# Inverse roots of two layer normalizations: fifteen VectorE steps with three iterations, or nine GpSimd steps with a power and one iteration

## The chip, the cores and the metric

The kernel runs on one core of one Trainium2 chip. The metric is device time in microseconds (us), the median of several executions. Engines are called as the profile calls them: PE is TensorE, DVE is VectorE, ACT is ScalarE, POOL is GpSimd, SP is SyncE, which only issues transfers here.

## What is computed

Sixteen batches of 384 tokens with 256 features pass one transformer block. The first 256 tokens of a batch come from a state-space convolution kernel, the last 128 are embedding rows. Cut to what matters here:

```
def _layernorm(x, axis=-1, eps=1e-05):
    m = jnp.mean(x, axis=axis, keepdims=True)
    v = jnp.var(x, axis=axis, keepdims=True)
    return (x - m) / jnp.sqrt(v + eps)
...
    h = jnp.concatenate([h, _L0_txt_ref(x_txt, L0_txt_W, L0_txt_b)], axis=1)
    h = h + _L0_attn_ref(_layernorm(h, axis=-1), ...)   # 16 heads of 16
    h = h + _L0_ffn_ref(_layernorm(h, axis=-1), ...)    # 16 experts, top 2, and a shared one
    return h
```

## The kernel before

A batch is 384 tokens, three tiles of 128 rows. After a first stage that builds the convolution kernels (to about 160 us), a loop written out in full runs periods n = -2 to 16. A full period has 48 turns. In turn k, PE computes a score tile of batch n+1 for its maximum (L1393, read by DVE at L1169) and a score tile of batch n for the exponential (L1406, read by ACT at L783); there are three banks for the first kind and two for the second. Every fourth turn PE multiplies by the values (L1417). The tables `PE_AT`, `ACT_AT` and `DVE_AT` say behind which turn each engine does which stage of some other batch: projections of batch n+2, output projection, second normalization, router and shared expert of batch n-1, first normalization of batch n+3. Each engine works through its list strictly in order, so a late instruction holds everything behind it on that engine. Two banks (`BM`) pass all the stages from PE to their readers.

The stages that matter here, by turn:

- Turn 16, DVE `moments`: the statistics (L985, L988) of `h1` of batch n-1, and the first three instructions of its root. Turns 17 to 21: ten more, two in a turn; turn 22: the last two, which write `shift` and `factor` (L1013, L1014). Among them, DVE turns k0, k1 of batch n+2 (L1023, L1024, turns 17 and 18) and combines them (L1032, L1033, turn 19). PE's `v01` (L1325, turn 18) waits for the bank that k0 was read from.
- ACT: `upper2` (L743, turn 20) and `upper3` (L747, turn 22; it waits for POOL's first `low` instruction), and in turns 23 to 25 `xn2` (L761), which applies `factor` and `shift` to the three tiles.
- PE turns 26 and 27: the transposes of `xn2`; turn 29: the router's product; turn 33: `rank`.
- Turn 26 and 27, DVE: the text bias (L1047), then the statistics of `gbuf` of batch n+3 and three instructions of its root; turns 35 to 40: the other twelve. ACT applies the result in turns 43 to 45 (L766). Turns 30 and 31 are the router's part on DVE: L1093 to L1103, then `chosen`: L1106, L1107, L1109, L1112; turn 33 is `ffn0` (L1134), turn 34 `rank` (L1116 on).
- POOL has no table but a list for a period: `low(n+2, 0)`, `low(n+2, 1)` (two subtractions each, L633 and L635, that split q and k into pieces), `residual(n+3)` (L643), `scatter(n-1)` (twelve indirect transfers), `gather(n+5)`.

A root on DVE: v + eps; -v/2 and the bits shifted right; the magic constant minus them; three times y = y * (1.5 - v y y / 2) in three instructions each; then shift and factor. That is fifteen instructions on tiles of 128 x 3, each after a wait on the one it needs. The mean and the variance of both normalizations lie in one tile, `mv`, the temporaries of both in `nwt`. Behind the loop come the routed experts' tiles (to about 1495 us) and the mixing of the results; the change touches neither.

Of the kernel before, what the change touches and what calls it, by code (L numbers as in the profile page):

```python
# [6 lines left out]
P = 128  # L7
NB = 16
# [5 lines left out]
TT = T // P  # L14
# [4 lines left out]
EPS = 1e-5  # L19
# [2 lines left out]
ROUND = 12582912.0  # L22
LN2_HI, LN2_LO = 0.693359375, -2.12194440e-4
EXP_TERMS = 7
MAGIC = 1597463007.0
LA = 4
LB = D // LA
HC = 32
# [17 lines left out]
POST_STEPS = 23  # L46


OUT_STEPS = 3 + 19 + 6 + 2 + 2
LN_STEPS = 19 + 1  # L50

# [36 lines left out]
def build(nc, x, x_txt, log_dt, inv_A_real, A_imag, B_ri, txt_W, txt_b, w_qkv, w_out, b_out,  # L88
          router_w, router_bias, up_proj, gate_proj, down_proj, sh_gate, sh_up, sh_down,
          rope_tables, identity, prefix, expert_rows, home_rows, spare_rows, zero_rows, out):  # L90
    f32, f32r, bf16, i32, u32 = (mybir.dt.float32, mybir.dt.float32r, mybir.dt.bfloat16, mybir.dt.int32,
                                 mybir.dt.uint32)
    ALU, ACT, AX = mybir.AluOpType, mybir.ActivationFunctionType, mybir.AxisListType
    V, S, PE, G = nc.vector, nc.scalar, nc.tensor, nc.gpsimd

    ctx = ExitStack()
    with ctx:
        def sb(name, shape, dt=f32):
            return ctx.enter_context(nc.sbuf_tensor(name, shape, dt))

        def sem(name):
            return ctx.enter_context(nc.semaphore(name))
# [33 lines left out]
        gbuf = [sb(f"gbuf{n}", [P, TT, D]) for n in range(2)]  # L136
# [5 lines left out]
        h1 = sb("h1", [P, TT, D])  # L142
# [13 lines left out]
        pos = sb("pos", [P, SLOTS], u32)  # L156
        lg = sb("lg", [P, TT, NE])
        bst = sb("bst", [P, TT, 6])
        mv = sb("mv", [P, TT, 2])
        nwt = sb("nwt", [P, 4, TT])  # L160
        factor, shift = sb("factor", [P, TT]), sb("shift", [P, TT])
        factor1, shift1 = sb("factor1", [P, TT]), sb("shift1", [P, TT])
        ident_b = sb("ident_b", [P, P], bf16)
# [76 lines left out]
        def high(a):  # L240

            return a.bitcast(bf16)[..., 1::2]
# [13 lines left out]
        presets = sem("presets")  # L256
# [7 lines left out]
        xn_ready = sem("xn_ready")  # L264
# [8 lines left out]
        upper = sem("upper")  # L273
        lower = sem("lower")
        stat1_ready = sem("stat1_ready")
        hres_ready = sem("hres_ready")
        text_added = sem("text_added")
        mx_in = [sem(f"mx_in{n}") for n in range(2)]
        stat_ready = sem("stat_ready")
# [47 lines left out]
                  26: ["M0"], 27: ["xn2T0"], 28: ["xn2T1"], 31: ["tanh0"], 35: ["tanh1"], 42: ["store"],  # L327
                  43: ["xn-0"], 44: ["xn-1"], 45: ["xn-2"]}
        DVE_AT = {0: ["pieces1"], 4: ["norm0"], 5: ["norm1"], 6: ["norm2"], 8: ["q0"], 9: ["q1"], 10: ["turned0"],
                  14: ["proj01"], 15: ["proj2"], 16: ["moments"], 17: ["k0", "root"], 18: ["k1", "root"],  # L330
                  19: ["turned1", "root"], 20: ["root"], 21: ["root"], 22: ["root_end"], 24: ["pieces0"],
                  26: ["rows_add"], 27: ["rows_bn"], 30: ["router"], 31: ["chosen"], 33: ["ffn0"], 34: ["rank"],
                  35: ["rows_root"], 36: ["rows_root"], 37: ["ffn1", "rows_root"], 38: ["rows_root"],
                  39: ["rows_root"], 40: ["rows_end"], 41: ["down01", "down2"]}

        def owner(n, name):

# [278 lines left out]
        def _(pool):  # L616
            pool.wait_ge(s_ids, 16)

            def gather(b):

                if b >= 2:
                    pool.wait_ge(xn_ready, TT * (b - 1))
                    pool.wait_ge(hres_ready, b - 1)
                pool.indirect_dma_start(gbuf[b % 2][:, 2, :], None, txt_W[:, :],
                                        bass.IndirectOffsetOnAxis(ap=ids[:, b:b + 1], axis=0)).then_inc(text_in[b % 2], 16)

            def low(b, s):

                pool.wait_ge(rope_done, 4 * b + 2 * s + 2)
                if b:  # L630
                    pool.wait_ge(upper, 4 * (b - 1) + 2 * s + 2)
                    pool.wait_ge(qk_out, 64 * b)
                G.tensor_tensor(R1[:, s, :, :], RC[:, s, :, :], high(RC[:, s, :, :]), ALU.subtract).then_inc(lower, 1)  # L633
                pool.wait_ge(lower, 4 * b + 2 * s + 1)
                G.tensor_tensor(TQ[:, s, :, 2, :], R1[:, s, :, :], high(R1[:, s, :, :]), ALU.subtract).then_inc(lower, 1)  # L635

            def residual(b):
# [26 lines left out]
            for n in range(3):  # L664
                G.memset(VP[n][:, :, :, DH].rearrange("p t h -> p (t h)"), 1.0).then_inc(pads, 1)
                G.memset(VP[n][:, :, :, DH + 1:32].rearrange("p t h w -> p (t h) w"), 0.0).then_inc(pads, 1)
            pool.wait_ge(s_const, 16 * 14)
            residual(0)
            gather(2)

            def period(n):
                if n + 2 < NB:
                    low(n + 2, 0)
                    low(n + 2, 1)
                if n + 3 < NB:
                    residual(n + 3)
                if n >= 1:
                    scatter(n - 1)
                if n + 5 < NB:
                    gather(n + 5)  # L680
# [176 lines left out]
        def _(dve):  # L857
# [116 lines left out]
            V.memset(nwt[:, :, :], 0.0).then_inc(presets, 1)  # L974
            dve.wait_ge(presets, 5)

            ln = Steps(dve, d_ln, LN_STEPS)
            ou = Steps(dve, d_out, OUT_STEPS)

            v, y, hv, t_ = (nwt[:, n, :] for n in range(4))  # L980

            def moments(step, src):

                for t in range(TT):
                    step.add(V.bn_stats(bst[:, t, :], src[:, t, :]))  # L985
                step.done()
                for t in range(TT):
                    step.add(V.bn_aggr(mv[:, t, :], bst[:, t, :]))  # L988
                step.done()

            def root(step, k):

                step.done()
                if k == 0:
                    step.add(V.tensor_scalar(v, mv[:, :, 1], EPS, None, ALU.add))
                elif k == 1:
                    step.add(V.tensor_scalar(hv, v, -0.5, None, ALU.mult))
                    step.add(V.tensor_scalar(t_.bitcast(i32), v.bitcast(i32), 1, None, ALU.logical_shift_right))  # L1000
                elif k == 2:
                    step.add(V.tensor_scalar(y.bitcast(i32), t_.bitcast(i32), -1.0, MAGIC, ALU.mult, ALU.add))
                elif k % 3 == 0:
                    step.add(V.tensor_tensor(t_, y, y, ALU.mult))
                elif k % 3 == 1:
                    step.add(V.tensor_tensor(t_, t_, hv, ALU.mult))
                else:
                    step.add(V.scalar_tensor_tensor(y, t_, 1.5, y, ALU.add, ALU.mult))

            def scaled(step, fac, shf, ready):  # L1010

                step.done()
                V.scalar_tensor_tensor(shf[:], mv[:, :, 0], -1.0, y, ALU.mult, ALU.mult).then_inc(ready, 1)  # L1013
                V.tensor_copy(fac[:], y).then_inc(ready, 1)  # L1014

            def turn(b, name):

# [17 lines left out]
            def stage(b, name):  # L1035
# [12 lines left out]
                    dve.sem_inc(text_added, 1)  # L1048
                elif kind == "rows_bn":
                    dve.wait_ge(rows_in[b % 2], 32 * (b // 2 + 1))  # L1050
                    moments(ln, gbuf[b % 2])
                    root(ln, 0)
                    root(ln, 1)
                elif kind == "rows_root":
                    for k in range(2):
                        root(ln, self_k[0])
                        self_k[0] += 1
                elif kind == "rows_end":
                    scaled(ln, factor1, shift1, stat1_ready)
                    ln.end()  # L1060
                elif kind in ("norm0", "norm1", "norm2"):
                    t = int(kind[-1])
# [16 lines left out]
                        .then_inc(read_sem(b, kind), 1)  # L1079
                elif kind == "moments":  # L1080
                    wait_read(dve, b, "proj01", "proj2")
                    moments(ou, h1)
                    root(ou, 0)
                    root(ou, 1)
                elif kind == "root":
                    for k in range(2):
                        root(ou, self_k[1])
                        self_k[1] += 1
                elif kind == "root_end":
                    scaled(ou, factor, shift, stat_ready)  # L1090
# [176 lines left out]
        def _(pe):  # L1267
# [114 lines left out]
            pe.wait_ge(presets, 5)  # L1382
            pe.wait_ge(ones_in, 32)

            def for_max(b, i):
# [189 lines left out]
```

## Time and profile before

| | |
|---|---|
| median of 3 runs | 1551.75 us (1550.31 to 1555.77) |
| the profiled execution's own time | 1547.48 us |
| span of its profile | 1545.6 us |
| mean granted TensorE clock | 0.909 of full speed |
| busy: PE, DVE, ACT, POOL | 74%, 68%, 42%, 30% of the span |

The span runs from the first to the last instruction; the profiled execution's own time has 1.9 us around it. The profiled execution lies 4.3 us below the median of the runs. In a row, the time in square brackets is the idle time of the engine just before the instruction, with what ended it. A matmul row gives a modelled end.

### The profile page before, as it was taken

To read this page: it belongs to the slowest core of one execution; us is meant where nothing else is said; L and a number is where in the kernel's file an instruction comes from. 1 tells how busy PE (TensorE), PEld (TensorE's weight loads), DVE (VectorE), ACT (ScalarE), POOL (GpSimd) and SP (SyncE) were. 2 spreads that over 40 slices of the span, in tenths; PEclk is the share of its full clock that TensorE was granted. 3 is DMA by queue.
4 is the path that set the end of the run, shared out by engine and by line. 5 is a ranking of instruction groups with operands and counts; after the bars stand their busy time and mean duration, and the time that the engine had idled before them with its cause. 6 is when DMAs were issued, how large, how long until landed. Compare 5 with 4: busy or idle time off the path is not lost. (4 is left out here: it accounts for less than half of the span.)

```text
span 1545.6 us, 24292 instructions
## 1 busy us (share of the span) xinstructions
PE 1136.1 (74%) x7076; PEld 646.5 (42%) x7077; DVE 1050.4 (68%) x2956; ACT 648.1 (42%) x1548; POOL 465.4 (30%) x459
## 2 busy tenths in 40 slices
PE   0224478888988988889889888898948558888840
PEld 0224223344444444444444444444424346666630
DVE  8997586787787787777877877777723424444448
ACT  0011215555545555655555555555526123333310
POOL 0000312142423323414323233133122326565630
PEclk9957668999999999999999999999969779999985
DMA  6001343323423423343234234252281235555559
GB/s 218 28 28 49 88 105 86 78 80 87 93 77 83 92 74 88 84 89 94 80 73 97 76 81 97 69 83 78 36 185 37 70 86 156 147 163 150 160 191 381
DMA packets 123757, 159.21 MB, mean 103 GB/s; under 512 B 48967, under 2 KB 100311, under 8 KB 122071
## 3 DMA queue, kind: packets, MB, share of 16 engines
q1 hardware_dynamic: 91702, 98.07, 25.7%
q0 software_dynamic: 16128, 35.72, 7.5%
q10 hardware_dynamic: 15824, 24.17, 5.2%
q8 instruction: 50, 0.82, 0.3%
q14 instruction: 53, 0.43, 0.1%
HBM read 92.13 MB, written 67.62 MB: 103 GB/s over the span
## 5 line engine op out<-in xcount | busy, mean ns | idle before, releaser
L1169 DVE TENSOR_REDUCE mx<-bank 128x1 f32<-128x384 f32 x768 | 409.1, 553 | 192.2 <-PE bank L1393 183.9
L783 ACT ACTIVATE EX<-bank 128x384 f32<-128x384 f32 x768 | 370.9, 493 | 399.1 <-PE bank L1406 379.1
L1393 PE MATMUL bank<-KO,QO 96*128 96x384 bf16 x768 | 264.7, 347 | 42.8 <-DVE mx L1169 33.3
L1406 PE MATMUL bank<-QO,KO 99*128 99x384 bf16 x768 | 257.6, 337 | 37.8 <-ACT EX L783 35.0
L653 POOL DMA_INDIRECT x_d<-xn,pos x96 | 93.5, 974 | 272.6 <-DVE pos L1125 248.3
L1417 PE MATMUL bank<-EX,VP 128*32 128x384 f32 x1536 | 172.6, 522 | 0.8 <-ACT EX L783 0.8
L1482 PE MATMUL bank<-moe_arena 128*128 x448 | 120.6, 392 | 39.3 <-ACT moe_arena L838 24.9
L1393 PEld LDWEIGHTS bank<-KO,QO 96*128 96x128 bf16 x768 | 76.4, 100 | 170.1 <-DVE mx L1169 87.7
L633 POOL TENSOR_TENSOR R<-RC 128x768 f32<-128x768 f32 x32 | 47.0, 1468 | 332.6 <-DVE RC L1033 332.6
L691 POOL DMA_INDIRECT y_d<-moe_arena,xm x112 | 109.6, 979 | 117.2 <-DVE moe_arena L1245 83.3
L1235 DVE SCALAR_TENSOR_TENSOR moe_arena<-moe_arena,bank 128x128 f32<-128x128 f32 x112 | 32.2, 288 | 147.2 <-ACT moe_arena L842 147.2
L1406 PEld LDWEIGHTS bank<-QO,KO 99*128 99x128 bf16 x768 | 75.9, 99 | 120.4 <-ACT EX L783 66.8
L1284 PE MATMUL bank<-ssm_arena 64*64 64x64 f32 x1024 | 39.3, 250 | 114.5 <-DVEq L963 114.5
L656 POOL DMA_INDIRECT home_d<-homes,pos x96 | 93.0, 968 | 29.3 <-issue 29.3
L1319 PE MATMUL bank<-xnT,wqkv 128*128 128x384 f32 x256 | 99.1, 515 | 1.2 <-ACT xnT L723 1.2
L1482 PEld LDWEIGHTS bank<-moe_arena 128*128 128x128 f32 x448 | 77.6, 193 | 52.5 <-issue 45.9
L1284 PEld LDWEIGHTS bank<-ssm_arena 64*64 64x64 f32 x1024 | 38.8, 162 | 114.6 <-issue 58.3
L842 ACT ACTIVATE moe_arena<-bank 128x128 f32<-128x128 f32 x112 | 31.1, 278 | 104.8 <-PE bank L1482 104.8
L1499 PE MATMUL bank<-moe_arena 128*128 x224 | 67.6, 384 | 0.0
L838 ACT COPY moe_arena<-bank 128x256 f32<-128x256 f32 x112 | 41.7, 373 | 56.0 <-PE bank L1461 55.8
L1300 PE MATMUL bank<-ident,xn 128*128 128x128 f32 x192 | 35.1, 298 | 38.5 <-ACT xn L766 21.3
L1319 PEld LDWEIGHTS bank<-xnT,wqkv 128*128 128x128 f32 x256 | 47.8, 199 | 32.2 <-issue 5.4
(190 smaller groups left out, 1881.3 us busy)
## 6 DMA issues: line engine op xcount, KB each, us to landing
qk_d<-TQ SPq DMA_DIRECT2D x64, 288.0 KB, 2.8
moe_arena<-x_d SPq DMA_DIRECT2D x112, 128.0 KB
QO<-qk_d SPq DMA_DIRECT2D x64, 192.0 KB
KO<-qk_d SPq DMA_DIRECT2D x64, 192.0 KB
moe_arena<-y_d SPq DMA_DIRECT2D x12, 1024.0 KB, 7.6
QO<-qk_d SPq DMA_DIRECT2D x64, 96.0 KB
KO<-qk_d SPq DMA_DIRECT2D x64, 96.0 KB
h_d<-h ACTq DMA_DIRECT2D x16, 384.0 KB
```

The source lines that it names most:

```text
L653: pool.indirect_dma_start(x_d[:, :], bass.IndirectOffsetOnAxis(ap=pos[:, j:j + 1], axis=0), xn2[:, j // TOPK, :], None).then_inc(x_scat, 16)
L656: pool.indirect_dma_start(home_d[:, :], bass.IndirectOffsetOnAxis(ap=pos[:, j:j + 1], axis=0), homes[:, b * SLOTS + j:b * SLOTS + j + 1], ...
L691: pool.indirect_dma_start(y_d[:, :], bass.IndirectOffsetOnAxis(ap=xm[t % (2 * TG)][:, 0:1], axis=0), yb[t % TG], None).then_inc(y_out[t % ...
L783: S.activation(EX[:, i % EXN, :], PB[(UNITS * n + i) % 2][:, 0:T], ACT.Exp).then_inc(exp_done, 1)
L1169: V.tensor_reduce(mx[:, t, h:h + 1], PA[(UNITS * b + i) % 3][:, 0:T], AX.X, ALU.max, negate=True)\
L1284: ins = PE.matmul(bank[u % 8][rows, n * LB:(n + 1) * LB], CC[q % 2][rows, r, hp, :, :].rearrange("p a c -> p (a c)"), VV[q % 2][rows, r, h ...
L1319: ins = PE.matmul(ps[:, 0:T], wqkv[:, n, lo:lo + P], xnT[:, n, :], start=(n == 0), stop=(n == 1))
L1393: PE.matmul(PA[w % 3][:, 0:T], QO[b % 2][0:OPS, h, t * P:(t + 1) * P], KO[b % 2][0:OPS, h, :], start=True, stop=True).then_inc(a_full, 1)
L1406: PE.matmul(PB[w % 2][:, 0:T], KO[b % 2][0:OPS + 3, h, t * P:(t + 1) * P], QO[b % 2][0:OPS + 3, h, :], start=True, stop=True).then_inc(b_f ...
L1417: ins = PE.matmul(BP[32 * j:32 * j + 32, 0:T], VP[b % 3][:, t, 4 * g + j, :], EX[:, (4 * q + j) % EXN, :], start=(t == 0), stop=(t == TT - ...
L1482: ins = PE.matmul(bank[2 + n][:, 0:2 * ED], xT[n][:, k, :], wgu[:, k, bass.ds(e * (2 * ED), 2 * ED)], start=(k == 0), stop=(k == 1))
L1499: PE.matmul(bank[6 + n][:, 0:D], hT[n], wdn[:, bass.ds(e * D, D)], start=True, stop=True)\
```

## The change

POOL takes over both roots. DVE keeps the statistics and signals each of the three L988 instructions; the first normalization's statistics go to a tile of their own, `mv1`, and DVE waits, before it writes new ones, for the root that read the old ones. POOL's list gets `out_root(n-1)` between the two `low` steps and `rows_root(n+3)` ahead of `residual(n+3)`; before the loop it does `rows_root(0)` ahead of `residual(0)`. A root on POOL is nine instructions of 128 x 3: v + eps; y = v to the power -0.5; -v/2; then one iteration in four; then mean times factor, and its negative. Each waits for the one before, but for -v/2, which follows the power without a wait. Consumers wait for the same semaphores as before. The magic constant and the clearing of `nwt` go.

```
+        half = sb("half", [P, TT])[:, :]
...
         DVE_AT = {...
-                  14: ["proj01"], 15: ["proj2"], 16: ["moments"], 17: ["k0", "root"], 18: ["k1", "root"],
-                  19: ["turned1", "root"], 20: ["root"], 21: ["root"], 22: ["root_end"], 24: ["pieces0"],
+                  14: ["proj01"], 15: ["proj2"], 16: ["moments"], 17: ["k0"], 18: ["k1"],
+                  19: ["turned1"], 24: ["pieces0"],
                   26: ["rows_add"], 27: ["rows_bn"], 30: ["router"], 31: ["chosen"], 33: ["ffn0"], 34: ["rank"],
-                  35: ["rows_root"], 36: ["rows_root"], 37: ["ffn1", "rows_root"], 38: ["rows_root"],
-                  39: ["rows_root"], 40: ["rows_end"], 41: ["down01", "down2"]}
+                  37: ["ffn1"], 41: ["down01", "down2"]}
...
+            def root(b, mean, ready, fac, shf, done, read):
+
+                v, y, hv, t_ = (nwt[:, n, :] for n in range(4))
+                pool.wait_ge(ready, TT * (b + 1))
+                if b:
+                    pool.wait_ge(read, TT * b)
+                G.tensor_scalar(v, mean[:, :, 1], EPS, None, ALU.add).then_inc(root_step, 1)
+                steps[0] += 1
+                pool.wait_ge(root_step, steps[0])
+                G.tensor_tensor(y, v, half, ALU.pow).then_inc(root_step, 1)
+                G.tensor_scalar(hv, mean[:, :, 1], EPS, -0.5, ALU.add, ALU.mult).then_inc(root_step, 1)
+                steps[0] += 2
+                pool.wait_ge(root_step, steps[0])
+                G.tensor_tensor(t_, y, y, ALU.mult).then_inc(root_step, 1)
...
+                G.tensor_tensor(t_, t_, hv, ALU.mult).then_inc(root_step, 1)
...
+                G.tensor_scalar(t_, t_, 1.5, None, ALU.add).then_inc(root_step, 1)
...
+                G.tensor_tensor(fac[:], t_, y, ALU.mult).then_inc(done, 1)
+                pool.wait_ge(done, 2 * b + 1)
+                G.tensor_tensor(t_, mean[:, :, 0], fac[:], ALU.mult).then_inc(root_step, 1)
...
+                G.tensor_scalar(shf[:], t_, -1.0, None, ALU.mult).then_inc(done, 1)
...
+            G.memset(half, -0.5).then_inc(root_step, 1)
+            steps[0] += 1
+            rows_root(0)
...
                 if n + 2 < NB:
                     low(n + 2, 0)
+                if n >= 1:
+                    out_root(n - 1)
+                if n + 2 < NB:
                     low(n + 2, 1)
                 if n + 3 < NB:
+                    rows_root(n + 3)
                     residual(n + 3)
...
                 for t in range(TT):
-                    step.add(V.bn_aggr(mv[:, t, :], bst[:, t, :]))
-                step.done()
+                    V.bn_aggr(mean[:, t, :], bst[:, t, :]).then_inc(ready, 1)
```

## Rows read from the trace of the kernel before

**Rows 1.** Busy time of one period: PE, PEld, DVE, ACT, POOL, clock, DMA.

```profile
911.90:973.30 61.40, 54.41 (x319) 27.68 (x315) 47.76 (x145) 33.69 (x75) 19.31 (x18) 0.97 0.34 80
```

**Rows 2.** Waits from 400 to 1000 us: total, times, longest.

```profile
PE bank L1393 <- DVE mx L1169: 20.4, 20, 1.3
...
ACT xn L761 <- DVE factor L1014: 14.5, 10, 1.5
```

**Rows 3.** DVE's timeline of one period, turns 16 to 22: start, duration.

```profile
920.27 0.31 DVE L988 BATCH_NORM_AGGREGATE mv<-bst 128x2 f32<-128x6 f32 x3
...
921.04 0.55 DVE L1169 TENSOR_REDUCE mx<-bank 128x1 f32<-128x384 f32 x1
...
926.37 1.46 DVE L1006 TENSOR_TENSOR nwt<-nwt 128x3 f32<-128x3 f32 x1
...
928.22 1.16 DVE L1008 SCALAR_TENSOR_TENSOR nwt<-nwt 128x3 f32<-128x3 f32 x1
...
930.76 0.16 DVE L1014 COPY factor<-nwt 128x3 f32<-128x3 f32 x1
```

**Rows 4.** POOL's timeline of the same stretch.

```profile
926.34 1.47 POOL L633 TENSOR_TENSOR R<-RC 128x768 f32<-128x768 f32 x1 [11.48 <-DVE RC L1033]
927.89 1.47 POOL L635 TENSOR_TENSOR TQ<-R 128x768 bf16<-128x768 f32 x1
934.89 1.81 POOL L643 TENSOR_TENSOR hres<-gbuf,bout 128x768 f32<-128x768 f32 x1 [5.54 <-DVEq L1048]
```

**Rows 5.** PE's timeline of the same stretch: v01, turns 23 and 24, xn2T1.

```profile
922.57 1.99 PE L1325 MATMUL bank<-wqkv,xnT 128*128 128x256 f32 x8 [0.92 <-DVE rb L1024]
...
928.35 0.34 PE L1393 MATMUL bank<-KO,QO 96*128 96x384 bf16 x1 [0.71 <-DVE mx L1169]
...
930.18 0.36 PE L1393 MATMUL bank<-KO,QO 96*128 96x384 bf16 x1 [1.33 <-DVE mx L1169]
...
935.41 0.52 PE L1300 MATMUL bank<-ident,xn 128*128 128x128 f32 x3 [0.74 <-ACT mxT L723]
```

**Rows 6.** ACT's timeline of the same stretch: upper3 and the first xn2.

```profile
928.26 0.85 ACT L747 COPY TQ<-R 128x768 bf16<-128x768 bf16 x1
...
930.95 0.60 ACT L761 ACTIVATE xn<-h,shift,factor 128x256 f32<-128x256 f32 x1 [1.45 <-DVE factor L1014]
```

**Rows 7.** Busy time by stretch inside that period (columns as in rows 1).

```profile
921.00:925.00 4.00, 3.08 (x18) 2.15 (x15) 3.62 (x13) 0.56 (x2) 0.00 (x0) 1.00 0.01 4
...
927.00:930.20 3.20, 1.16 (x9) 0.28 (x5) 3.13 (x7) 2.50 (x5) 2.27 (x2) 1.00 0.00 0
930.20:932.00 1.80, 1.80 (x8) 0.48 (x12) 1.80 (x8) 1.05 (x3) 0.00 (x0) 0.54 0.95 298
```

**Rows 8.** PE's timeline of the same turns in period 1.

```profile
316.57 0.32 PE L1393 MATMUL bank<-KO,QO 96*128 96x384 bf16 x1 [1.33 <-DVE mx L1169]
...
320.92 0.52 PE L1300 MATMUL bank<-ident,xn 128*128 128x128 f32 x3 [0.31 <-ACT mxT L723]
```

**Rows 9.** DVE's timeline, turns 27 to 31 of the period of rows 3.

```profile
936.48 0.31 DVE L988 BATCH_NORM_AGGREGATE mv<-bst 128x2 f32<-128x6 f32 x3
...
941.35 0.15 DVE L1106 COPY topv<-tv 128x6 f32<-128x6 f32 x1
...
941.90 0.21 DVE L1112 CAST ohb<-oh 128x96 bf16<-128x96 f32 x1
```

**Rows 10.** PE's timeline, rank in turn 33.

```profile
943.75 0.21 PE L1354 MATMUL bank<-ohb,pfx_b 128*128 128x112 bf16 x1 [0.26 <-DVE tu L1134]
```

**Rows 11.** Groups of POOL's and DVE's instructions by form: count, busy us, mean ns.

```profile
L1565 POOL MEMSET const-float32-0.0<- 128x1 f32 x1 | 0.1, 98 | 0.2 <-issue 0.2
...
L1006 DVE TENSOR_TENSOR nwt<-nwt 128x3 f32<-128x3 f32 x96 | 31.9, 332 | 1.4
```

**Rows 12.** DVE's timeline in period 16: from the last statistics to the factor.

```profile
1205.40 0.31 DVE L988 BATCH_NORM_AGGREGATE mv<-bst 128x2 f32<-128x6 f32 x3
...
1208.36 0.16 DVE L1014 COPY factor<-nwt 128x3 f32<-128x3 f32 x1
```

More of the change, by code:

```diff
@@ L24 @@
 EXP_TERMS = 7
-MAGIC = 1597463007.0
 LA = 4
@@ L46 @@
 POST_STEPS = 23
-OUT_STEPS = 3 + 19 + 6 + 2 + 2
-LN_STEPS = 19 + 1
+OUT_STEPS = 3 + 3 + 6 + 2 + 2
+LN_STEPS = 3 + 1
 def val(b, per, c, step=2):
@@ L158, in build @@
         bst = sb("bst", [P, TT, 6])
-        mv = sb("mv", [P, TT, 2])
+        mv, mv1 = sb("mv", [P, TT, 2]), sb("mv1", [P, TT, 2])
         nwt = sb("nwt", [P, 4, TT])
+        half = sb("half", [P, TT])[:, :]
         factor, shift = sb("factor", [P, TT]), sb("shift", [P, TT])
@@ L275, in build @@
         stat1_ready = sem("stat1_ready")
+        mean_ready, mean1_ready = sem("mean_ready"), sem("mean1_ready")
+        root_step = sem("root_step")
         hres_ready = sem("hres_ready")
@@ L617, in _ @@
             pool.wait_ge(s_ids, 16)
+            steps = [0]
             def gather(b):
@@ L635, in low, with out_root, rows_root @@
                 G.tensor_tensor(TQ[:, s, :, 2, :], R1[:, s, :, :], high(R1[:, s, :, :]), ALU.subtract).then_inc(lower, 1)
+            def root(b, mean, ready, fac, shf, done, read):
[12 more added lines that the diff above has]
+                steps[0] += 1
+                pool.wait_ge(root_step, steps[0])
+                G.tensor_tensor(t_, t_, hv, ALU.mult).then_inc(root_step, 1)
+                steps[0] += 1
+                pool.wait_ge(root_step, steps[0])
+                G.tensor_scalar(t_, t_, 1.5, None, ALU.add).then_inc(root_step, 1)
+                steps[0] += 1
+                pool.wait_ge(root_step, steps[0])
+                G.tensor_tensor(fac[:], t_, y, ALU.mult).then_inc(done, 1)
+                pool.wait_ge(done, 2 * b + 1)
+                G.tensor_tensor(t_, mean[:, :, 0], fac[:], ALU.mult).then_inc(root_step, 1)
+                steps[0] += 1
+                pool.wait_ge(root_step, steps[0])
+                G.tensor_scalar(shf[:], t_, -1.0, None, ALU.mult).then_inc(done, 1)
+            def out_root(b):
+                root(b, mv, mean_ready, factor, shift, stat_ready, xn2_ready)
+            def rows_root(b):
+                root(b, mv1, mean1_ready, factor1, shift1, stat1_ready, xn_ready)
             def residual(b):
@@ L666, in _ @@
                 G.memset(VP[n][:, :, :, DH + 1:32].rearrange("p t h w -> p (t h) w"), 0.0).then_inc(pads, 1)
+            G.memset(half, -0.5).then_inc(root_step, 1)
+            steps[0] += 1
+            rows_root(0)
             pool.wait_ge(s_const, 16 * 14)
@@ L973, in _, with moments @@
             V.tensor_copy(ident_b[:, :], ident[:]).then_inc(presets, 1)
-            V.memset(nwt[:, :, :], 0.0).then_inc(presets, 1)
-            dve.wait_ge(presets, 5)
+            dve.wait_ge(presets, 4)
             ln = Steps(dve, d_ln, LN_STEPS)
             ou = Steps(dve, d_out, OUT_STEPS)
-            v, y, hv, t_ = (nwt[:, n, :] for n in range(4))
-            def moments(step, src):
+            def moments(step, src, mean, ready):
                 for t in range(TT):
@@ L987, in moments @@
                 for t in range(TT):
-                    step.add(V.bn_aggr(mv[:, t, :], bst[:, t, :]))
-                step.done()
[L991 to L1014, printed above, removed]
+                    V.bn_aggr(mean[:, t, :], bst[:, t, :]).then_inc(ready, 1)
             def turn(b, name):
@@ L1050, in stage @@
                     dve.wait_ge(rows_in[b % 2], 32 * (b // 2 + 1))
[L1051 to L1059, printed above, removed]
+                    if b:
+                        dve.wait_ge(stat1_ready, 2 * b)
+                    moments(ln, gbuf[b % 2], mv1, mean1_ready)
                     ln.end()
@@ L1081, in stage @@
                     wait_read(dve, b, "proj01", "proj2")
[L1082 to L1090, printed above, removed]
+                    if b:
+                        dve.wait_ge(stat_ready, 2 * b)
+                    moments(ou, h1, mv, mean_ready)
                 elif kind == "router":
@@ L1170, in largest @@
                     .then_inc(a_read, 1)
-            self_k = [2, 2]
-            for name in ("rows_add", "rows_bn") + ("rows_root",) * 5 + ("rows_end",):
+            for name in ("rows_add", "rows_bn"):
                 stage(0, name)
             def period(n):
-                self_k[:] = [2, 2]
                 for k, scored, staged in turns(n):
@@ L1380, in stage @@
                     ins.then_inc(m_full, 1)
-            pe.wait_ge(presets, 5)
+            pe.wait_ge(presets, 4)
             pe.wait_ge(ones_in, 32)
```

## The prediction

> **What bounds the kernel now.** I read the time by periods first. A full period takes 61.4 us, PE is busy for 54.4 of them and DVE for 47.8 [rows 1]. So PE is the nearest to a bound, but 7 us a period are lost, and the question is whether DVE causes any of them where it works on roots. The waits say yes, in two places: in ten periods PE waits 20.4 us for DVE's maximum before a score tile, about 2 us a period, and ACT waits 1.45 us a period for `factor` [rows 2].
>
> The timelines then show the place. From turn 16 to turn 22 DVE is nearly always busy. The second normalization's statistics end at 920.58, the factor only at 930.92 [rows 3], though the fifteen steps need 2.8 us when nothing lies between them, as in period 16 [rows 12]; the rest is DVE's other work in the same queue. Two of the steps are long: L1006 takes 1.46 us and L1008 1.16 us, where neighbours of the same kind take 0.16 [rows 3]. Both last until one of POOL's two `low` instructions is over, which start at 926.34 and 1.55 us later [rows 4]. A DVE instruction that reads and writes only SBUF waits here for a POOL instruction of that length. The group of L1006 shows it for the whole run: 96 instructions with a mean of 332 ns [rows 11]; an excess of 0.17 x 96 = 16.5 us at 1.3 us each makes 13 stalls, one in each of periods 1 to 13, the ones that have both a root of batch n-1 and a `low` step.
>
> What that does to PE: it stands 0.71 and 1.33 us in front of the tiles of turns 23 and 24 [rows 5]; ACT stands 1.45 us in front of the first `xn2` [rows 6]. And behind it the granted clock falls: over the 3.2 us in which PE is busy for 1.16 it is still 1.00 (2.4 GHz), over the next 1.8 us it is 0.54, about the 1.2 GHz level, although PE is then busy throughout [rows 7]. In period 1 the same stall is followed by no drop, and from turn 24 to the transpose of turn 27 it takes 320.92 - 316.57 = 4.35 us there and 935.41 - 930.18 = 5.23 us here [rows 5, 8]. The drop costs 0.88 us a period.
>
> **The change part by part.**
>
> *Second normalization's root leaves DVE.* Three steps sit between the statistics and turn 17: 921.04 - 920.58 = 0.46 us [rows 3]. k0 is read that much earlier, and `v01`, for which PE stands 0.92 us, comes 0.46 earlier [rows 5]. ACT then reaches the first `xn2` 0.46 us earlier and no longer stands there for 1.45: 1.9 us. This is the floor. If the clock's drop goes too, it is 1.9 + 0.9 = 2.8, the ceiling. The PE time left idle in turns 22 to 26 would be like that of turn 18, where PE is busy for 3.08 of 4 us and the clock stays 1.00 [rows 7], but ACT, now the next one late, still makes PE wait some tenths. I take 2.5. Thirteen periods: -32.5 us. In period 14, which has no `low`, only the first 0.46 us: -0.5.
>
> *First normalization's root leaves DVE.* Its three steps in turn 27 and twelve in turns 35 to 40 lie where PE doesn't wait for DVE's maximum; what hides them is PE's own work. Priced at 0; at most 0.2 us a period.
>
> *The root on POOL, price T.* No row shows a short arithmetic instruction on POOL. From below: a memset of one element takes 0.098 us [rows 11] and a dependent successor starts 0.07 us after its producer (L633 to L635 [rows 4]); nine times 0.17 is 1.5 us. From above: nine of the longest, 1.81 + 0.07 [rows 4], 16.9 us. The long ones are long by their size: 1.47 us for 768 elements is 1.9 ns for one [rows 4], so 3 elements cost next to nothing, and a short step lies near the memset. I take 0.2 + 0.07 for eight of them. The power is a function that POOL evaluates nowhere in this trace; I take three steps' worth, 0.6 + 0.07. T = 2.2 + 0.7 = 2.9 us.
>
> *Cover of T in the loop.* POOL's queue is empty from the end of `low(n+2, 0)` to 926.34 [rows 4], so `out_root` starts at once. Behind it stand `low(n+2, 1)` and, for that, `upper3` on ACT, which would now start at about 928.26 - 0.46 = 927.8 [rows 6] and needs one `low` instruction done: the root must be over by 927.8 - 1.47 - 0.07 = 926.2, which is T up to 5.6 us from 920.6. Above that each microsecond of T costs one in each of the 13 periods.
>
> *`residual` moves behind `rows_root`.* It ran from 934.89 to 936.70, beside DVE work that it didn't hold up [rows 4]. Now it begins T + 0.07 after the statistics of turn 27 (936.79) and lasts 1.81. At 941.35, 4.56 us after them, DVE begins four SBUF-only instructions, L1106 to L1112, over at 942.11 [rows 9]. They stall for s = T + 0.07 + 1.81 - 4.56, if s is positive and `residual` begins before they are over. T = 2.9 gives 0.2 us. DVE is on the path there: `rank` on PE waits 0.26 us for DVE's L1134, next in that queue [rows 10]. Twelve periods (1 to 12) have both: +2.6 us.
>
> *The ends.* Where nothing else runs, T takes the place of 2.8 us directly: ahead of the loop and in period 16 [rows 12]. With T = 2.9: 0.
>
> What the rows show of POOL's arithmetic is 1.47 us for 768 elements [rows 4]. A rule of the Trainium skill speaks against the move: its GPSIMD Engine Reference, section Performance versus the Vector engine, holds VectorE about twice as fast at elementwise work. By it T would be an estimated 2 x 2.8 = 5.6 us and the sum -33 + 2 x 2.8 = -27 us, beside the -30 below; no row here has a short POOL step that could decide.
>
> **Sum.** -32.5 - 0.5 + 2.6 = -30.4 us against the profiled execution's 1547.5: 1517.1. The median of the runs lies 4.3 us above that execution, so I predict 1551.75 - 30.4 = 1521 us.
>
> **Rivals.**
>
> *The residual collides.* T between 3.7 and about 5.2 puts L643 over L1106 to L1112: s = 1.0 to 1.8 us (no more than the instruction itself) in 12 periods, +12 to +22 us, and the ends cost 2 to 5. Time 1533 to 1546. For it: DVE instructions were held for 1.46 us by such an instruction [rows 3]. Against: it needs T in that band.
>
> *The root is so slow that it becomes the wait (slower).* The place is `upper3` and `xn2` behind POOL. With T above 5.6, 13 x (2.5 - (T - 5.6)) is left, less 2 x (T - 2.8) at the ends: zero at T = 7.3. If the power alone takes 8 us, T is 10.2, and the time 1551.75 + 13 x 2.1 + 15 = 1594. For it: no row has a power; against: three elements are little beside the 768 of a 1.47 us instruction [rows 4].
>
> *Every step costs twice what I take, but nothing stands in the way.* T of 5.2 to 5.6: `residual` passes behind the four instructions, only the ends cost 5 us: 1524 us. Between 5.6 and 7.3 the time rises from there to 1552.
>
> *What is gained is given back.* PE reaches turn 28 earlier and stands later, for instance for q and k pieces that still come through POOL. Against it: the pieces of batch n+2 are wanted only in the next period. Time 1545 to 1552.
>
> **How the numbers follow.** A measurement of this kernel tells 0.3% (4.7 us) from no change. The forecast (T below 3.7) has 0.62, its own range 1509 to 1532: -13 x 2.8, -3 for the rows' side and -3 for the ends at T = 1.5 on the one side; floor of 1.9 and s of 1.0 on the other. The collision has 0.15, the slow root (T above 7.3) 0.10, T from 5.2 to 7.3 0.05, given back 0.08. Faster: 0.62 + 0.15 + 0.03 = 0.80; same: 0.02 of the 5.2 to 7.3 case and most of given back, 0.08; slower: 0.12. The range goes from 1509 to 1546, the far end of the collision, and leaves out the slow root and the upper part of the last two cases, under 0.2.
>
> **What would show it.** In the profile after: DVE busy about 7 us a period less (thirty steps of 0.16 and the 2.3 us by which two are longer [rows 3]); PE's waits of 0.71 and 1.33 us in turns 23 and 24 gone; ACT's wait for the factor gone; the granted clock 1.00 over turns 22 to 27; a period near 59 us. T is read on POOL from the first to the last of nine instructions, and s in the durations of L1106 to L1112's successors. The prediction is wrong if POOL's power takes several microseconds, if ACT now waits for POOL, or if the period stays at 61.4 us with the waits gone.

## The result, and the profile after

The changed kernel takes 1514.82 us (median of 4 runs, 1510.98 to 1519.27), the kernel before 1553.34 us on the same chip (4 runs, 1550.31 to 1555.77): a ratio of 0.9759, 95% interval 0.9734 to 0.9784. So it is 2.4% faster, 6 us faster than the predicted 1521 us and inside the range. The profiled execution is the fastest of the four, 1510.98 us with a span of 1509.1 us; its span is 36.5 us shorter than that of before.

One period, in the view of busy time by stretch, in the columns of [rows 1]:

```profile
886.70:945.20 58.50, 53.15 (x319) 27.43 (x315) 42.48 (x115) 33.44 (x75) 24.46 (x35) 1.00 0.37 83
```

It is 2.9 us shorter. DVE has 30 instructions less and is busy 5.3 us less, POOL 5.2 us more, and the granted clock is 1.00 where it was 0.97. The period's middle, in the order of time and across engines (it answers to [rows 3 to 7]). First the timeline of POOL, from the root's first step to the two `low` instructions (L636 and L638 now):

```profile
895.56 0.24 POOL L646 TENSOR_SCALAR nwt<-mv 128x3 f32<-128x3 f32 x1 [5.81 <-DVE mv L1032]
895.89 0.90 POOL L649 TENSOR_TENSOR nwt<-nwt,half 128x3 f32<-128x3 f32 x1
896.87 0.20 POOL L650 TENSOR_SCALAR nwt<-mv 128x3 f32<-128x3 f32 x1
897.15 0.19 POOL L653 TENSOR_TENSOR nwt<-nwt 128x3 f32<-128x3 f32 x1
...
898.57 0.24 POOL L667 TENSOR_SCALAR shift<-nwt 128x3 f32<-128x3 f32 x1
900.67 1.47 POOL L636 TENSOR_TENSOR R<-RC 128x768 f32<-128x768 f32 x1 [1.86 <-DVE RC L1051]
902.21 1.47 POOL L638 TENSOR_TENSOR TQ<-R 128x768 bf16<-128x768 f32 x1
```

The root runs from 895.56 to 898.81, T = 3.25 us, and POOL then stands idle for 1.86 us until DVE gives it the next `RC`. PE's timeline of turns 18 to 28:

```profile
896.89 1.99 PE L1329 MATMUL bank<-wqkv,xnT 128*128 128x256 f32 x8 [0.35 <-DVE rb L1042]
...
902.38 0.34 PE L1410 MATMUL bank<-QO,KO 99*128 99x384 bf16 x1 [0.26 <-DVE mx L1175]
...
903.88 0.34 PE L1410 MATMUL bank<-QO,KO 99*128 99x384 bf16 x1 [0.54 <-ACT EX L830]
...
907.23 0.52 PE L1304 MATMUL bank<-ident,xn 128*128 128x128 f32 x3 [0.26 <-ACT mxT L770]
```

`v01` waits 0.35 us for 0.92. The waits of 0.71 and 1.33 us before the tiles for the maximum in turns 23 and 24 [rows 5] are gone; PE now waits 0.26 and 0.54 us before tiles for the exponential (L1410), the second time for ACT. From 400 to 1000 us PE's waits for DVE's maximum fall from 20.4 us [rows 2] to 2.6, and ACT's wait for the factor isn't in that list any more. In the stretches that answer to the last two of [rows 7] the clock doesn't fall:

```profile
901.50:904.20 2.70, 1.91 (x16) 0.62 (x16) 2.28 (x9) 2.70 (x7) 2.10 (x2) 1.00 0.00 0
904.20:906.00 1.80, 1.38 (x14) 0.45 (x13) 0.92 (x3) 1.80 (x6) 0.00 (x0) 1.00 0.71 237
```

Behind the statistics of turn 27, `residual` (L683) begins after the first normalization's root and meets DVE's work on `chosen` (it answers to [rows 9, 10]; timelines of POOL, DVE and PE):

```profile
912.01 1.81 POOL L683 TENSOR_TENSOR hres<-gbuf,bout 128x768 f32<-128x768 f32 x1
...
913.18 0.15 DVE L1112 COPY topv<-tv 128x6 f32<-128x6 f32 x1
913.24 0.15 DVE L1113 CAST ef<-ti 128x6 f32<-128x6 uint32 x1
913.43 0.51 DVE L1115 TENSOR_TENSOR oh<-erow,ef 128x96 f32<-128x96 f32 x1
...
915.72 0.21 PE L1358 MATMUL bank<-ohb,pfx_b 128*128 128x112 bf16 x1 [0.39 <-DVE tu L1140]
```

One instruction, L1115, is held until `residual` ends; elsewhere it takes 0.26 us. `rank` on PE waits 0.39 us for 0.26.

In period 16, where nothing covers the root ([rows 12]), 3.64 us pass from the start of the last statistics to the end of `shift`, for 3.12 to the end of `factor` before (DVE's and POOL's timelines):

```profile
1168.21 0.31 DVE L1032 BATCH_NORM_AGGREGATE mv<-bst 128x2 f32<-128x6 f32 x3
...
1171.62 0.23 POOL L667 TENSOR_SCALAR shift<-nwt 128x3 f32<-128x3 f32 x1
```

POOL's steps in groups by form, over the whole run (busy us, mean ns, idle before):

```profile
L649 POOL TENSOR_TENSOR nwt<-nwt,half 128x3 f32<-128x3 f32 x32 | 28.5, 892 | 2.7
...
L646 POOL TENSOR_SCALAR nwt<-mv 128x3 f32<-128x3 f32 x32 | 7.6, 239 | 216.2 <-DVE mv L1032 216.1
...
L653 POOL TENSOR_TENSOR nwt<-nwt 128x3 f32<-128x3 f32 x32 | 6.1, 192 | 2.7
```

**Where the time went.** A mark that every kernel here has is the start of DVE's statistics of `h1`, once in each of periods 1 to 16. It cuts the span into four: up to the first mark (ahead of period 1's turn 16), twelve intervals (the full periods), the last three intervals, and all behind the last mark.

```
                          before   after   change
up to the first mark      305.55   308.81   +3.3
twelve intervals          736.45   702.22  -34.2   (-2.85 each)
last three intervals      162.29   156.07   -6.2
behind the last mark      341.31   342.00   +0.7
span                     1545.6   1509.1   -36.5
```

### The profile page after: what moved, and what is told of

It reads as the page before. It is cut to its first block and busy times, and to the rows that moved or that the text cites. A ratio compares the mean times of both kernels' runs of the same rounds, so it can differ in the third digit from the quotient of the medians.

```text
span 1509.1 us, 24113 instructions
## 1 busy us (share of the span) xinstructions
PE 1116.8 (74%) x7076; PEld 640.4 (42%) x7077; DVE 964.5 (64%) x2475; ACT 644.3 (43%) x1548; POOL 546.8 (36%) x748
## 5 line engine op out<-in xcount | busy, mean ns | idle before, releaser
L1175 DVE TENSOR_REDUCE mx<-bank 128x1 f32<-128x384 f32 x768 | 403.1, 552 | 239.9 <-PE bank L1397 231.5
L1410 PE MATMUL bank<-QO,KO 99*128 99x384 bf16 x768 | 252.5, 331 | 47.7 <-ACT EX L830 41.3
L1397 PE MATMUL bank<-KO,QO 96*128 96x384 bf16 x768 | 260.0, 341 | 18.3 <-DMA KO<-qk_d 14.9
L1421 PE MATMUL bank<-EX,VP 128*32 128x384 f32 x1536 | 164.8, 501 | 0.8 <-ACT EX L830 0.8
L1410 PEld LDWEIGHTS bank<-QO,KO 99*128 99x128 bf16 x768 | 75.3, 99 | 143.7 <-ACT EX L830 86.7
L636 POOL TENSOR_TENSOR R<-RC 128x768 f32<-128x768 f32 x32 | 47.0, 1467 | 212.6 <-DVE RC L1051 212.6
L646 POOL TENSOR_SCALAR nwt<-mv 128x3 f32<-128x3 f32 x32 | 7.6, 239 | 216.2 <-DVE mv L1032 216.1
```

The costliest lines, as they stand in the source:

```text
L1397: PE.matmul(PA[w % 3][:, 0:T], QO[b % 2][0:OPS, h, t * P:(t + 1) * P], KO[b % 2][0:OPS, h, :], start=True, stop=True).then_inc(a_full, 1)
L1410: PE.matmul(PB[w % 2][:, 0:T], KO[b % 2][0:OPS + 3, h, t * P:(t + 1) * P], QO[b % 2][0:OPS + 3, h, :], start=True, stop=True).then_inc(b_f ...
L1421: ins = PE.matmul(BP[32 * j:32 * j + 32, 0:T], VP[b % 3][:, t, 4 * g + j, :], EX[:, (4 * q + j) % EXN, :], start=(t == 0), stop=(t == TT - ...
```

## The experiments

Ten kernels, each timed beside the kernel before on its chip. The table gives the ratio, and the same cut of the profiled span; the single periods follow from the second column. "T" is the root on POOL from first to last step.

```
kernel                  ratio [95%]               first   12 int.  last 3  span
before                                            305.6   736.5    162.3  1545.6
changed                 0.9759 [0.9734, 0.9784]   308.8   702.2    156.1  1509.1
e1 second root only     0.9734 [0.9703, 0.9764]   309.1   700.9    158.2  1506.7
e2 first root only      1.0024 [1.0000, 1.0047]   312.0   737.5    162.9  1552.4
e3 low later            1.0235 [1.0147, 1.0324]   325.0   767.9    163.7  1597.0
e4 two more powers      0.9844 [0.9810, 0.9879]   311.5   703.3    167.9  1525.4
e5 five more powers     1.0271 [1.0233, 1.0308]   310.7   746.0    178.8  1581.3
e6 first root longer    0.9847 [0.9818, 0.9876]   310.5   713.4    162.3  1527.9
e7 residual first       0.9774 [0.9750, 0.9798]   311.1   700.7    158.9  1512.6
e8 port                 0.9934 [0.9906, 0.9962]   311.7   724.5    159.5  1536.0
e9 DVE, two iterations  0.9769 [0.9738, 0.9801]   302.8   708.2    160.5  1507.8
e10 DVE, early          0.9883 [0.9849, 0.9917]   304.0   721.4    161.0  1525.6
```

**One root at a time (e1, e2).** In e1 the first root's fifteen steps are back on DVE, in turns 27 and 35 to 40, in a tile of their own; in e2 it is the second root's that are back, as before.

```
e1:  -            rows_root(0)      ...   -                    rows_root(n + 3)
     +  35: ["rows_root"], 36: ["rows_root"], 37: ["ffn1", "rows_root"], 38: ["rows_root"], ...
e2:  -                if n >= 1:
     -                    out_root(n - 1)
     +  17: ["k0", "root"], 18: ["k1", "root"], 19: ["turned1", "root"], 20: ["root"], ...
```

> Only the second normalization's root on POOL; the first one's fifteen steps are back on DVE. If what counts is where the second root lies in DVE's queue: all of the gain, 1511 to 1517 us, since PE doesn't wait where the first root lies. If the gain goes by the number of steps that leave DVE: half of it, about 1534.

> Only the first normalization's root on POOL; the second one's steps are back on DVE between turns 16 and 22. By place: no gain, 1550 to 1557 us, with the long L1006 and L1008 of before and ACT's 1.45 us wait back. By number of steps: about 1534.

e1 is at 1509.22 us, e2 at 1553.35. The whole gain is the second root's: e1's twelve intervals are 35.6 us shorter than before's, e2's 1 us longer. In e2 the long steps are back, 1.46 and 1.16 us, 13 times each, and so is ACT's wait of 1.45 us for the factor. The first root's move brings nothing: e1's intervals are even 1.4 us shorter in all than those of the changed kernel. e1 has the lowest ratio here, but its interval overlaps that of the changed kernel, so it isn't shown to be faster.

**Residual ahead of the first root (e7).**

```
-                    rows_root(n + 3)
                     residual(n + 3)
+                    rows_root(n + 3)
```

> The changed kernel with residual ahead of the first root on POOL, as before the change. L1115 falls from a mean of 0.44 back to 0.26 us and PE's wait before rank from 0.39 to 0.26: 12 x 0.13 to 0.25, 1.6 to 3 us faster than the changed kernel. If residual costs nothing where it is: the same.

1515.23 us, ratio 0.9774: in the whole time the move can't be told from the changed kernel. In the profile it can: L1115 takes 0.26 us again, `rank` waits 0.26, and a period takes 58.37 us for 58.49. The collision of the prediction exists and costs 0.13 us a period, 1.5 us in all, less than these runs can resolve.

**The first root 0.93 us longer (e6),** by a second, unused power, so that `residual` starts later still. (From batch 4 on.)

```
+                for _ in range(more):
+                    G.tensor_tensor(spare, v, half, ALU.pow).then_inc(root_step, 1)
+                    steps[0] += 1
+                    pool.wait_ge(root_step, steps[0])
```

> One more power in the first root on POOL, from batch 4 on, so that residual begins 0.97 us later, over L1115 of the changed kernel. If residual holds the router's steps on DVE and PE's rank behind them: 12 x 0.97 = 12 us, about 1526. If PE has slack there: 1515.

1528.42 us, ratio 0.9847. Each period is 0.93 us longer than in the changed kernel, just what T grew by; L1120 below is L1115 of the changed kernel (timelines of POOL, DVE and PE):

```profile
923.92 1.81 POOL L688 TENSOR_TENSOR hres<-gbuf,bout 128x768 f32<-128x768 f32 x1
...
924.16 0.15 DVE L1117 COPY topv<-tv 128x6 f32<-128x6 f32 x1
924.22 0.15 DVE L1118 CAST ef<-ti 128x6 f32<-128x6 uint32 x1
924.40 1.44 DVE L1120 TENSOR_TENSOR oh<-erow,ef 128x96 f32<-128x96 f32 x1
...
927.63 0.21 PE L1363 MATMUL bank<-ohb,pfx_b 128*128 128x112 bf16 x1 [1.32 <-DVE tu L1145]
```

So the changed kernel sits at the edge of the rival *the residual collides*: at T = 3.22 of this root it costs 0.13 us, and the next 0.93 us cost 0.93. Longer ones weren't run.

**The second root longer (e4, e5),** by the same unused powers in `out_root`, two and five of them.

> The changed kernel with two more powers (into a scratch tile, 0.97 us each) in the second root on POOL: its chain grows from 3.2 to 5.2 us. By the cover of 5.6 us: the loop stays at 58.5 us a period, and only the end pays about 2 us: 1515 to 1519. If POOL's root is already what ACT waits for: 13 x 1.9 = 25 us, about 1540.

> Five more powers in the second root: a chain of 8.1 us. By the cover of 5.6 us: 13 periods lose 2.5 us each and the ends some 7: 1550 to 1560, all of the gain. If the chain has more cover than that: 1520 to 1530.

Both totals miss: 1528.17 us where 1515 to 1519 stood, and 1588.49 where 1550 to 1560 stood. The parts of the span show where. e4's miss doesn't lie where the cover was worked out, e5's does in part: its twelve intervals lose 43.7 us against the changed kernel, where 12 x 2.5 = 30 stood. In e4's twelve intervals only 1.1 us are lost, 0.09 a period. Of e5's, the typical one takes 61.35 us, 2.86 more than the changed kernel's; here are POOL, ACT and PE in it (timelines):

```profile
684.35 4.60 POOL L655 TENSOR_TENSOR spare<-nwt,half 128x3 f32<-128x3 f32 x5
...
690.44 0.23 POOL L672 TENSOR_SCALAR shift<-nwt 128x3 f32<-128x3 f32 x1
690.65 1.46 POOL L637 TENSOR_TENSOR R<-RC 128x768 f32<-128x768 f32 x1
...
692.14 0.83 ACT L799 COPY TQ<-R 128x768 bf16<-128x768 bf16 x1 [2.23 <-POOL R L637]
...
693.42 0.34 PE L1415 MATMUL bank<-QO,KO 99*128 99x384 bf16 x1 [2.88 <-ACT EX L835]
```

T is 7.9 us from 682.76, `low` starts when the root ends, `upper3` waits 2.23 us for it and stands 2.36 us later behind the mark than in the changed kernel. The prediction's formula, T - 5.6, gives 2.3. The other half microsecond goes with the clock, which falls here too: 0.50 in the 2 us from 695.25. Seven of the twelve intervals were longer still. In five of them the clock is lower than in the typical one, where its mean is 0.97: 0.90 in the one of 66.27 us, 0.95 in four of 62.06 to 62.73. Two more take 61.69 and 61.74 us. Why the clock differs between periods with the same steps stays open.

Most of the rest of both misses is in the last three intervals, +11.8 us in e4 and +22.7 in e5 against the changed kernel, where the expectations took about 2 and some 7. In e4's last interval, 36.77 us in the changed kernel and 42.60 here, T's own 1.9 us are there, and about 3 more go with PE at a lower clock: in the two windows of 6 us from the interval's third `xn2` on the clock is 0.50 and 0.68, in the changed kernel 1.00 and 1.00. That the two powers made it fall isn't shown: in e6, whose second root is the changed kernel's and where PE's waits in this place are the same, it falls here too (0.72 in the first such window), and the interval takes 39.56 us.

```profile
1148.49:1154.49 6.00, 5.35 (x24) 3.23 (x25) 0.00 (x0) 3.46 (x9) 0.00 (x0) 0.50 0.01 3
1154.49:1160.49 6.00, 6.00 (x22) 3.62 (x26) 2.55 (x16) 1.88 (x5) 0.00 (x0) 0.68 0.00 0
```

The interval ahead of it (73.65 us in e4) holds a stretch in which PE stands while ACT sends off the transfers of the expert weights (21.3 us in the changed kernel); it differs by up to 3.4 us between kernels whose second root is the same (67.8 to 71.2 in the changed kernel, e1, e6, e7, e8), so not all of its increase is the root's.

**DVE's stalls brought back alone (e8).** The changed kernel, with four unused SBUF-only DVE steps of 128 x 3, two behind `turned1` in turn 19 and two in turn 20, where POOL's `low` runs.

```
-                  19: ["turned1"], 24:
+                  19: ["turned1", "dum"], 20: ["dum"], 24:
...
+                        V.tensor_tensor(dum[:, 1 - k, :], dum[:, k, :], dum[:, k, :], ALU.mult).then_inc(dum_step, 1)
```

> The changed kernel with four idle DVE steps of 128 x 3 (a product in a scratch tile, SBUF to SBUF), two behind turned1 in turn 19 and two in turn 20, where POOL's second low step runs. If being held by POOL is the price: two of them take over a microsecond, PE waits in turns 23 and 24 again, and 13 periods lose 1.2 to 2.9 us each: 1531 to 1553 us. If only the steps' own 4 x 0.16 us count: 1515 to 1519.

1540.43 us, ratio 0.9934: about 27 us of the gain are gone, though the factor comes as early as in the changed kernel (`xn2` 9.63 us behind the mark in both). Timelines of DVE, POOL and PE, then windows of 6 us in two periods, without and with a drop of the clock:

```profile
922.34 1.65 DVE L1104 TENSOR_TENSOR dum<-dum 128x3 f32<-128x3 f32 x2
...
922.51 1.47 POOL L638 TENSOR_TENSOR R<-RC 128x768 f32<-128x768 f32 x1 [1.86 <-DVE RC L1055]
924.05 1.47 POOL L640 TENSOR_TENSOR TQ<-R 128x768 bf16<-128x768 f32 x1
...
924.38 1.35 DVE L1104 TENSOR_TENSOR dum<-dum 128x3 f32<-128x3 f32 x2
...
924.51 0.34 PE L1406 MATMUL bank<-KO,QO 96*128 96x384 bf16 x1 [0.71 <-DVE mx L1184]
...
926.35 0.32 PE L1406 MATMUL bank<-KO,QO 96*128 96x384 bf16 x1 [1.33 <-DVE mx L1184]
```

```profile
923.90:929.90 6.00, 3.69 (x24) 1.32 (x24) 5.56 (x16) 5.07 (x12) 1.54 (x2) 1.00 0.30 100
...
983.48:989.48 6.00, 4.04 (x20) 1.47 (x21) 4.57 (x13) 4.10 (x9) 1.55 (x2) 0.72 0.30 100
```

PE's two waits are back to the hundredth of a microsecond, 0.71 and 1.33. Of the eleven intervals from the second mark on, four keep the clock at 1.00 in spite of them and take 59.58 to 59.88 us; the seven with a drop take 60.27 to 60.97. So the four steps, two of them held, cost 59.58 - 58.49 = 1.1 us a period without a drop, and the drop that mostly follows them 0.7 to 1.4.

A rule of the Trainium skill fits these rows (SBUF — State Buffer, section Who interferes with whom): a DVE instruction with two inputs in SBUF contends with a GpSimd instruction that reads SBUF, and a DVE copy or cast contends in its 2-port modes. The trace agrees on the first half: steps with two SBUF inputs are held (L1104 here, L1120 in e6, 1.44 us for 0.26). On the second half it decides little, since no run shows the mode in which a copy ran: the float32 copy and cast of 128 x 6 ahead of L1120 took their usual 0.15 us under the same `residual`, while a bfloat16 copy of 128 x 24 (`ms`) that met `low` in e4 took 0.84 us where 0.17 is usual. Steps with one input can be held too. In the kernel before, in an early period, L999 of the first normalization's root takes 1.72 us for 0.17 and ends with `residual` (timelines of POOL and DVE):

```profile
182.55 1.80 POOL L643 TENSOR_TENSOR hres<-gbuf,bout 128x768 f32<-128x768 f32 x1
...
182.65 1.72 DVE L999 TENSOR_SCALAR nwt<-nwt 128x3 f32<-128x3 f32 x1
```

**Taking POOL's work out of the way instead (e3).** The kernel before, with the second `low` held until the factor is written, and `upper3` moved to turn 28.

```
                     low(n + 2, 0)
+                    if n >= 1:
+                        pool.wait_ge(stat_ready, 2 * n)
                     low(n + 2, 1)
...
-  22: ["upper3"], ...  28: ["xn2T1"]
+  28: ["xn2T1", "upper3"]
```

> The kernel before, with all thirty steps on DVE, but POOL's second low step begins only when the second root's factor is written, and ACT's upper3 moves from turn 22 to 28. No DVE step of that root lies beside a long POOL instruction any more. If the two steps held by POOL (2.3 us a period) are the main loss: L1006 and L1008 fall to 0.16 us, PE's waits in turns 23 and 24 and the clock's drop go, 1513 to 1525 us. If the mere number of steps in that place is the loss: 1540 to 1552.

1577.19 to 1598.82 us, ratio 1.0235: slower, outside both expectations. The held steps are gone (the groups that answer to L1006 and L1008 have a longest of 0.17 us) and `xn2` comes 9.65 us behind the mark for 11.78, as the theory wants. But `low` now falls on other steps of DVE, those that split the maxima in turn 24, and the q and k pieces come late for the next period. PE's and POOL's timelines of one period:

```profile
905.25 1.47 POOL L633 TENSOR_TENSOR R<-RC 128x768 f32<-128x768 f32 x1 [13.82 <-DVE factor L1016]
...
908.35 0.34 PE L1381 MATMUL bank<-ident_b,ms 128*24 128x128 bf16 x3 [1.70 <-DVE ms L1165]
...
935.50 0.34 PE L1395 MATMUL bank<-KO,QO 96*128 96x384 bf16 x1 [1.19 <-DMA KO<-qk_d]
...
937.61 0.50 PE L1408 MATMUL bank<-QO,KO 99*128 99x384 bf16 x1 [1.77 <-DMA QO<-mxT]
```

PE waits up to 4.2 us for `KO`, which it did not in a full period before. The experiment changed two things at once and decides nothing about the root; it shows that the pieces have little slack, which the rival *what is gained is given back* named.

**Does the root have to leave DVE? (e9, e10)** The kernel before with the whole second root ahead of `turned1`; e9 has two iterations in place of three, so its factor is less exact.

```
-  17: ["k0", "root"], 18: ["k1", "root"], 19: ["turned1", "root"], 20: ["root"], 21: ["root"], 22: ["root_end"],
e9:  +  17: ["k0", "root"], 18: ["k1", "root", "root", "root_end"], 19: ["turned1"],
e10: +  17: ["k0"], 18: ["k1"] + 5 * ["root"] + ["root_end"], 19: ["turned1"],
...
                 elif kind == "root_end":
e9:  +               root(ou, self_k[1])
```

> The kernel before, both roots on DVE; the second root has two iterations in place of three (so its factor is less exact), twelve steps, all of them ahead of turned1, so that none runs beside POOL's low step. Theory (what counts is that the factor is written and no root step runs beside low, on whichever engine): the held steps and ACT's wait for the factor go; turned1 and the maxima of turns 18 and 19 come 5 x 0.16 = 0.8 us later, so less is gained than with POOL, about 2 us in each of 13 periods: 1525 us (1518 to 1533). Rival (the root has to leave DVE, whose queue is full between turns 16 and 22): the later maxima and the later low step cost PE what is saved: 1545 to 1556.

> The kernel before with the second root's fifteen steps unchanged but all ahead of turned1, in turns 16 and 18. Theory: as in the kernel with two iterations, but turned1, low, upper3 and the maxima come 8 x 0.16 = 1.3 us later; about 1.5 us gained in each of 13 periods: 1532 us (1523 to 1542), slower than with two iterations. Rival (the root has to leave DVE): 1545 to 1556.

1513.13 us (0.9769) and 1532.29 us (0.9883). The theory's numbers hold for e10; e9 is faster than its range. In the loop's full periods no step is held and ACT doesn't wait for the factor. In e9 the clock stays at 1.00; what is left against the changed kernel is `v01`'s wait and `low` and `upper3` coming later with `turned1` (first PE's timeline in e9, then ACT's in e10). In e10 the clock falls in six of the twelve intervals: these take 60.25 to 60.69 us, the other six 59.68 to 59.99; one of each stands below, in the columns of [rows 1].

```profile
896.46 1.99 PE L1326 MATMUL bank<-wqkv,xnT 128*128 128x256 f32 x8 [0.92 <-DVE rb L1024]
...
903.45 0.34 PE L1407 MATMUL bank<-QO,KO 99*128 99x384 bf16 x1 [0.55 <-ACT EX L783]
```

```profile
913.46 0.83 ACT L743 COPY TQ<-RC 128x768 bf16<-128x768 bf16 x1 [0.58 <-DVE RC L1033]
```

```profile
543.76:603.44 59.68, 53.30 (x316) 27.45 (x316) 46.51 (x146) 33.58 (x75) 20.30 (x18) 1.00 0.36 89
603.44:664.12 60.68, 54.57 (x316) 28.07 (x316) 46.52 (x146) 33.72 (x75) 20.30 (x18) 0.97 0.34 86
```

e9's period is 58.97 us, 0.5 more than the changed kernel's, about `v01`'s 0.57. That its total is level comes from ahead of the first mark, where it runs the instructions of the kernel before, and from behind the last one; so level totals are in part luck here. Four fifths of the gain a period, 2.35 of 2.85 us, are to be had without POOL by twelve steps that are over before `low` begins, and 1.3 us with all fifteen (e10).

## Why the prediction was right

The mechanism was right and the time 6 us too long. In part the nearness is luck: against the spans, the forecast is 6.8 us short of the gain in the twelve intervals and 3.2 short in the last three, while 4.0 us, which it put at nothing, were lost ahead of the first mark and behind the last. By its terms:

- *Second root, 2.5 us in each of 13 periods.* Mis-sized: without the collision (e7) a full period is 61.40 - 58.37 = 3.03 us shorter. Behind the mark `xn2` is 11.78 - 9.63 = 2.15 us earlier, where the floor had 1.9 (0.57 at `v01` for 0.46, 1.58 for 1.45). The other 0.88 us lie behind `xn2`. Most of them are the clock's: the kernel before's own period 1, in which the clock doesn't fall, takes 60.68 us for 61.40, so over a whole period the drop costs 0.72 us and not the 0.88 read up to turn 27; the last 0.16 stay open. I took two thirds of the drop, expecting ACT's lateness to keep some. ACT still makes PE wait, 0.54 us in turn 24 and 0.52 before the first transpose of `xn2`, but the clock doesn't fall. The kernel before's period 1, in the columns of [rows 1]:

```profile
305.55:366.23 60.68, 53.34 (x316) 27.26 (x316) 47.73 (x145) 33.58 (x75) 20.33 (x18) 1.00 0.34 86
```

- *DVE's steps and POOL's `low`.* Shown by e8, which brings back the waits of 0.71 and 1.33 us with nothing else, and by e9 and e10, which remove them with the root on DVE. That a late `xn2` costs as much without any held step of the root on DVE is shown by e5: it is at 12.01 us there, and the period at 61.35, but in e5 ACT is held by `low` and not by the factor. e8, with held steps and an early factor, loses 1.1 to 2.5 us a period and e5 2.9, together more than the gain; so the two don't add up, which is why the floor of 1.9 didn't count PE's 2.04 us of waits again. No run has a late factor from DVE without held steps, so how the gain divides between them isn't shown.
- *First root, 0.* Right (e2: 1.0024 [1.0000, 1.0047]).
- *T = 2.9 us.* It is 3.25: the power takes 0.89 us for the 0.6 taken, the other eight steps 0.19 to 0.24 with gaps of 0.08, for 0.2 and 0.07. On DVE the fifteen steps took 2.8 [rows 12]. A rule of the Trainium skill was cited there (GPSIMD Engine Reference, section Performance versus the Vector engine: about twice as long), and the estimate by it was 5.6. The trace doesn't bear that out here: nine steps in place of fifteen kept T well below, while a step of 0.19 to 0.24 us is 1.2 to 1.5 times DVE's 0.16.
- *Cover of T, 5.6 us.* Right within the full periods: 0.09 us a period at T = 5.7 (e4, where two of the steps were also drawn out beside DVE's `turned1`), 2.36 us of delay at 7.9 (e5).
- *Residual's collision, 0.2 us x 12.* Found at 0.13 us, in part by luck. That four instructions stall together was wrong: of those that met `residual`, only the product of two SBUF tiles is held (e6), the copy and the cast run on. With the T of 3.22 that this root took, the prediction's formula gives 0.54; the short T had made up for it.
- *The ends, 0.* Mis-sized: 3.3 us lost up to the first mark, 6.2 won in the last three intervals where 3.0 were expected (one full period's 2.5, which is 3.1, and period 14's 0.5). What the traces show of the first: PE waits 6.42 us for `KO` at 236.32, where it waited 3.03 and went on at 236.08, since the transfer lands at the same time; behind it the granted clock is lower (0.91 for 0.98 from 240 to 260 us). But e1 has the shorter wait, 2.69 us, a clock of 0.88 there, and the same 309 us to the first mark. All eight kernels with a root on POOL have 309 to 312 us there, in one profiled execution each, e9 and e10 303 and 304. Yet kernels that run the same steps up to the mark scatter as much: the kernel before, e9 and e10 take 305.6, 302.8 and 304.0 us, and e1, which has only a memset on POOL besides and whose root on POOL first runs behind the mark, at 310.64 us, takes 309.1. So the 3.3 us aren't shown to be the change's. Of the last three intervals the middle one, 3.2 us shorter, holds the wait for the weights, which scatters by about that much.
- *DVE about 7 us a period less.* It is 5.3: a step's row has 0.16 us, but neighbours overlap, so each counts for about 0.1 in the busy time.
- *The forecast's own range, 1509 to 1532.* Its upper end doesn't come out of its terms: a floor of 13 x 1.9 + 0.5 us less 12 x 1.0 for the residual leaves a gain of 13 us, which is about 1538. The whole range, to 1546, covers that.

The slow root, on the other side, had the delay in the loop right (2.36 us for 2.3) and its cost too low: e5, at T = 7.9, loses 3.6 us a period against the changed kernel, with the clock's falls, and more at the ends than forecast. It is 2.7% slower than before, where the prediction put the break-even at 7.3 (its formula gives 7.4).

## What to carry to other kernels

Look for small instructions whose time has two levels in one group: a product of 128 x 3 at 0.16 and at 1.46 us was held by another engine here, and moving its chain in its own queue, ahead of that engine's long instruction, gave 1.2% with all its steps (e10) and 2.3% with three fewer (e9), against 2.4 and 2.7% for moving it to POOL. A wait of a microsecond on PE can cost nearly as much again through the clock behind it (0.7 us in the kernel before, 0.7 to 1.4 in e8), so price a removed wait with and without the drop. Before a chain is moved to a queue with other work, follow what stands behind it there: the same root had 2.4 us of slack at one place of POOL's list and none at the other.

## What the runs showed of the hardware

- POOL's power on 128 x 3 takes 0.89 us, four to five times an ordinary step of that size (0.19 to 0.24); five in a row, each waiting for the one before, took 4.60.
- The holding goes both ways. In e4 POOL's short steps meet DVE's `RC` (L1055, L1056), and two of them take 0.65 and 0.34 us for 0.23 and 0.19 (timelines of DVE and POOL):

```profile
903.19 0.55 DVE L1055 TENSOR_TENSOR RC<-ra,rb 128x384 f32<-128x384 f32 x1
...
903.18 0.65 POOL L664 TENSOR_SCALAR nwt<-nwt 128x3 f32<-128x3 f32 x1
903.91 0.34 POOL L667 TENSOR_TENSOR factor<-nwt 128x3 f32<-128x3 f32 x1
```

- The same waits of PE, 0.71 and 1.33 us in the same turns, were followed by a drop of the granted clock in seven of eleven periods of e8 and by none in four.
